# A later wait for a small store, a flipped expert sum, and a reordered last stage with residual sums on GpSimd

### What does this kernel compute?

```python
x = x + recurrence(layernorm(x), ctx, ctx)     # 128 steps: state = tanh(blend @ A.T + inp @ Bm.T); out = state @ Wo.T + bo
x = x + experts24_top2(layernorm(x))           # 24 experts of 128x512x128 with gelu; plus its own input
x = x + cross_attention(layernorm(x), ctx, lens)   # softmax over 128 keys, tanh(concat @ W_out.T + b_out)
# the last block, on x:
h = rmsnorm(x) ; q, k, v = h @ Wq, (h @ Wdown) @ Wup      # 16 heads of width 8
att = softmax(einsum('bthd,btgd->bthg', q, k) / sqrt(8))  # over heads, within one token
x = x + (einsum('bthg,btgd->bthd', att, v) @ Wo + bo)
h2 = rmsnorm(x); gate = softmax(h2 @ Wg + bg)
x = x + einsum('btd,edf,bte->btf', h2, We, gate)          # 8 gated experts, all of them
```

### What does the change do?

Four things are done together.

- GpSimd's wait for the store of the bias rows, and the load behind it, move from iteration `j == -1` to `j == 0` of the first stage's loop, behind the normalisation of tile 2 instead of ahead of it.
- The sum of the four remaining slices of the gated experts was four matmuls of the identity with `wg`. It is now four accumulating transposes of `wg` (`moT` in PSUM), a copy by ScalarE to SBUF, and one transpose back.
- The sum `x + xn` of the last stage is done by GpSimd for sequences 0 to 12 and by VectorE for 13 to 15 (`LATE = 13`).
- All engines' operations of the last stage stand in another order, with other offsets from `i` for some, and other PSUM banks: the qkv result and the scores in bank 0, four small results in bank 1, the head sums in bank 6, their transposes and the output projection in bank 4, the probabilities' transpose and the experts' sum in bank 3. VectorE's loop has 28 iterations instead of 29, ScalarE's 28 instead of 26, GpSimd's 27 instead of 24, TensorE's 27 as before.

```diff
@@ GpSimd, first stage @@
-                if j == -1:
+                if j == 0:
                     pool.wait_ge(st_rows, 16)
                     pool.dma_start(rows, rows_dram).then_inc(st_rows, 16)
@@ GpSimd, last stage @@
-            for i in range(0, B + 8):
+            for i in range(0, B + 11):
...
+                if (t := seq(i - 11)) is not None and t < LATE:
+                    pool.wait_ge(d_xf2, t + 1)
+                    pool.wait_ge(d_h, t + 1)
+                    g.tensor_tensor(x[:, t, :], x[:, t, :], xn[:, t, :], ALU.add).then_inc(d_acc, 1)
@@ ScalarE, last stage @@
+                if (t := seq(i - 12)) is not None:
+                    p = t % 2
+                    act.wait_ge(d_moT, TILES + t + 1)
+                    ge(act, d_moe, t - 1)
+                    s.activation(moT[:, p, :], bank[3][:, 256:384], ACT.Copy).then_inc(d_cmo, 1)
@@ TensorE, last stage @@
-                    for k in range(4):
-                        ins = mm(bank[4][:, 128:256], ident[:], wg[:, p, tcol(k)], start=k == 0, stop=k == 3)
-                    ins.then_inc(d_moe, 1)
...
+                if (t := seq(i - 11)) is not None:
+                    p = t % 2
+                    pe.wait_ge(d_cmo, TILES + t + 1)
+                    ge(pe, d_cpT, upto(t + 9))
+                    ge(pe, d_out, t)
+                    flip(bank[3][:, 128:256], moT[:, p, :]).then_inc(d_moe, 1)
...
+                if (t := seq(i - 10)) is not None:
+                    p = t % 2
+                    pe.wait_ge(d_half, t + 1)
+                    ge(pe, d_cpT, upto(t + 9))
+                    ge(pe, d_out, t)
+                    for k in range(4):
+                        ins = flip(bank[3][:, 256:384], wg[:, p, tcol(k)], start=k == 0)
+                    ins.then_inc(d_moT, 1)
@@ VectorE, last stage @@
-            for i in range(0, B + 13):
+            for i in range(0, B + 12):
...
-                if (t := seq(i - 12)) is not None:
-                    dve.wait_ge(d_xf2, t + 1)
-                    dve.wait_ge(d_h, t + 1)
-                    v.tensor_tensor(x[:, t, :], x[:, t, :], xn[:, t, :], ALU.add).then_inc(d_acc, 1)
...
+                if (t := seq(i - 9)) is not None and t >= LATE:
+                    dve.wait_ge(d_xf2, t + 1)
+                    dve.wait_ge(d_h, t + 1)
+                    acc_ok[t] = own(v.tensor_tensor(x[:, t, :], x[:, t, :], xn[:, t, :], ALU.add))
```

More of the change, by code:

```diff
@@ L171, in build @@
         yg = [room(B * D, 1).rearrange("p u (b d) -> p (u b) d", b=B) for _ in range(2)]
-        xn3, xn3T, pr, pT, t3, hrow, hTd, OT, h2, h2T, junk = (room(D) for _ in range(11))
+        xn3, xn3T, pr, pT, t3, hrow, hTd, OT, h2, h2T, junk, moT = (room(D) for _ in range(12))
         qkv = room(3 * D, 4)
@@ L258, in hd @@
             return ap.rearrange("p (a b) -> p a b", a=a, b=b)
+        LATE = 13
         def seq(i):
@@ L568, in _ @@
             nme3_ok, nme4_ok, nm3_ok, nm4_ok, ssq_ok = ({}, {}, {}, {}, {})
-            for i in range(0, B + 10):
-                if (t := seq(i - 8)) is not None:
+            for i in range(0, B + 12):
+                if (t := seq(i - 1)) is not None:
                     p = t % 2
[L572 to L594, removed]
+                    own.need(nm3_ok[t])
+                    ge(act, d_xn3T, t - 1)
+                    s.activation(xn3[:, p, :], x[:, t, :], ACT.Identity, bias=nm3[:, p, :], scale=r3[:, p, :]).then_inc(d_xn3, 1)
                 if (t := seq(i - 2)) is not None:
@@ L624, in _ @@
                     ge(act, d_pv1, t - 3)
[L625 to L640, removed]
+                    s.activation(qkv[:, t % 4, :], bank[0][:, 0:384], ACT.Copy).then_inc(d_cqkv, 1)
+                if (t := seq(i - 4)) is not None:
                     p = t % 2
@@ L658, in _ @@
                     ins.then_inc(d_wgB, 1)
-                if (t := seq(i - 3)) is not None:
+                if (t := seq(i - 9)) is not None:
                     p = t % 2
[L661 to L666, removed]
-                    p = t % 2
[L668 to L682, removed]
+                    act.wait_ge(d_xf2, t + 1)
+                    ssq_ok[t] = own(s.activation(junk[:, p, :], xn[:, t, :], ACT.Square, accum_out=ssq[:, p, :]))
+                if (t := seq(i - 6)) is not None:
+                    p = t % 2
+                    act.wait_ge(d_S, 2 * t + 2)
+                    ge(act, d_S2, t - 1)
+                    s.activation(ST[:, p, :], bank[6][:, 0:256], ACT.Copy).then_inc(d_cS, 1)
+                if (t := seq(i - 10)) is not None:
                     p = t % 2
@@ L691, in _ @@
                     p = t % 2
+                    act.wait_ge(d_r45, t + 1)
+                    own.need(nme4_ok[t])
+                    ge(act, d_h, t - 1)
+                    ge(act, d_xn, t - 1)
+                    nm4_ok[t] = own(s.activation(nm4[:, p, :], r45[:, p, :], ACT.Copy, scale=nme4[:, p, :]))
+                if (t := seq(i - 9)) is not None:
+                    p = t % 2
+                    own.need(ssq_ok[t])
+                    ge(act, d_r6, t - 1)
+                    s.activation(ve6[:, p, :], ssq[:, p, :], ACT.Identity, bias=rmse[:], scale=1.0 / D).then_inc(d_ssq, 1)
@@ new lines, in _ @@
+                if (t := seq(i - 1)) is not None:
+                    p = t % 2
+                    act.wait_ge(d_xn3T, t + 1)
+                    ge(act, d_o, t - 1)
+                    s.activation(xn3T[:, p, :], bank[1][:, 0:128], ACT.Copy).then_inc(d_cxn3, 1)
+                if (t := seq(i - 4)) is not None:
+                    p = t % 2
+                    own.need(nm4_ok[t])
+                    ge(act, d_hT, t - 1)
+                    s.activation(hrow[:, p, :], x[:, t, :], ACT.Identity, bias=nm4[:, p, 1:2], scale=r45[:, p, 1:2]).then_inc(d_h, 1)
@@ new lines, in _ @@
+                if (t := seq(i - 2)) is not None:
+                    p = t % 2
+                    act.wait_ge(d_rc, t + 1)
+                    s.activation(pr[:, p, :], pr[:, p, :], ACT.Copy, scale=rc1[:, p, :]).then_inc(d_p, 1)
+                if (t := seq(i - 10)) is not None:
+                    p = t % 2
+                    act.wait_ge(d_weA, t + 1)
+                    act.wait_ge(d_gexp, t + 1)
+                    ge(act, d_moe, t - 1)
+                    for e in range(4):
+                        ins = s.activation(wg[:, p, tcol(e)], bank[5][:][:, tcol(e)], ACT.Copy, scale=ge8[:, p, e:e + 1])
+                    ins.then_inc(d_wgA, 1)
@@ L692, in _ @@
+                if (t := seq(i - 5)) is not None:
+                    p = t % 2
                     own.need(nm4_ok[t])
                     s.activation(xn[:, t, :], x[:, t, :], ACT.Identity, bias=nm4[:, p, 0:1], scale=r45[:, p, 0:1]).then_inc(d_xn, 1)
-                if (t := seq(i - 8)) is not None:
+                if (t := seq(i)) is not None:
+                    p = t % 2
+                    act.wait_ge(d_mv3, t + 1)
+                    ge(act, d_xn3, t - 1)
+                    nme3_ok[t] = own(s.activation(nme3[:, p, :], mv3[:, p, 0:1], ACT.Copy, scale=-1.0))
@@ new lines, in _ @@
+                if (t := seq(i - 4)) is not None:
+                    p = t % 2
+                    act.wait_ge(d_hT, t + 1)
+                    ge(act, d_qkv, t - 1)
+                    s.activation(hTd[:, p, :], bank[1][:, 128:256], ACT.Copy).then_inc(d_chT, 1)
+                if (t := seq(i)) is not None:
+                    p = t % 2
+                    act.wait_ge(d_r3, t + 1)
+                    own.need(nme3_ok[t])
+                    ge(act, d_xn3, t - 1)
+                    nm3_ok[t] = own(s.activation(nm3[:, p, :], r3[:, p, :], ACT.Copy, scale=nme3[:, p, :]))
@@ L695, in _ @@
+                if (t := seq(i - 2)) is not None:
+                    p = t % 2
+                    act.wait_ge(d_pT, t + 1)
+                    ge(act, d_o, t - 1)
+                    s.activation(pT[:, p, :], bank[3][:, 0:128], ACT.Copy).then_inc(d_cpT, 1)
+                if (t := seq(i - 9)) is not None:
                     p = t % 2
@@ L921, in _ @@
                     fill(i)
-                if (t := seq(i - 2)) is not None:
+                if (t := seq(i)) is not None:
                     p = t % 2
-                    pe.wait_ge(d_cpT, t + 1)
-                    ge(pe, d_gmax, upto(t - 7))
-                    ge(pe, d_tanh, t)
-                    ge(pe, d_xf2, upto(t - 6))
-                    mm(bank[2][:, 0:128], xn3T[:, p, :], W("Wo1T"), stop=False)
-                    mm(bank[2][:, 0:128], pT[:, p, :], cw2[:, t, :], start=False).then_inc(d_o, 1)
+                    pe.wait_ge(d_xn3, t + 1)
+                    ge(pe, d_chT, upto(t - 4))
+                    ge(pe, d_cxn3, t)
+                    ge(pe, d_gmax, upto(t - 9))
+                    flip(bank[1][:, 0:128], xn3[:, p, :]).then_inc(d_xn3T, 1)
+                    fill(i)
+                if (t := seq(i - 5)) is not None:
+                    p = t % 2
+                    pe.wait_ge(d_cS, t + 1)
```

(143 more changed lines are left out.)

228 lines of the change are left out of this document (49 added, 179 removed).

### What did one profiled run look like?

The page is one execution under the profiler, slowest core; times in us unless marked ns, Lnnn a source line. Parts: engine busy times, 40 slices in busy tenths (PEclk is TensorE's granted clock), DMA queues, the critical chain, the costliest instruction groups (busy, mean ns, idle before and its releaser), DMA issues. The chain is left out here.

```text
span 427.9 us, 10551 instructions
## 1 busy us (share of the span) xinstructions
PE 403.1 (94%) x2829; PEld 323.5 (76%) x2829; DVE 327.4 (77%) x1278; ACT 244.2 (57%) x987; POOL 227.3 (53%) x283
## 2 busy tenths in 40 slices
PE   6799999999998599999999998999899999999996
PEld 2477777777765298999999994477778888888873
DVE  6566777777756468788778753589999999999973
ACT  2223333333332365556556561776798888888775
POOL 4113555555547654585755552467776577544020
PEclk9859999999999999999999999999999999999999
DMA  7703454545462443343222215100000000000000
GB/s 246 178 2 105 137 210 146 206 147 208 143 225 82 111 103 89 83 149 100 67 75 66 75 45 160 50 2 1 2 2 7 8 8 8 14 10 6 15 15 25
DMA packets 25662, 35.64 MB, mean 83 GB/s; under 512 B 4558, under 2 KB 18484, under 8 KB 25348
## 3 DMA queue, kind: packets, MB, share of 16 engines
q1 hardware_dynamic: 20996, 26.04, 20.4%
q0 software_dynamic: 3504, 7.48, 5.4%
q10 hardware_dynamic: 1104, 1.45, 1.0%
HBM read 25.53 MB, written 9.42 MB: 82 GB/s over the span
## 5 line engine op out<-in xcount | busy, mean ns | idle before, releaser
L558 ACT ACTIVATE rT<-bank,wbuf 128x128 f32<-128x128 f32 x220 | 62.8, 369 | 48.0 <-PE bank L710 48.0
L710 PE MATMUL bank<-lower,onesb 128*128 128x512 bf16 x256 | 84.5, 395 | 2.8 <-POOL lower L372 2.2
L844 PE MATMUL bank<-ident,wx 128*128 128x128 f32 x608 | 80.0, 274 | 3.7 <-ACT wx L681 1.1
L446 POOL DMA_INDIRECT said<-tiles_a,rows_y x55 | 60.6, 1101 | 41.9 <-DVE rows_y L1170 31.4
L844 PEld LDWEIGHTS bank<-ident,wx 128*128 128x128 f32 x608 | 68.9, 141 | 17.8 <-issue 7.9
L509 ACT ACTIVATE sT<-bank 128x16 f32<-128x16 f32 x128 | 23.6, 184 | 78.4 <-PE bank L710 78.3
L710 PE MATMUL bank<-wbuf,rT 128*128 128x128 f32 x440 | 58.3, 275 | 0.6 <-ACT rT L558 0.6
L710 PE MATMUL bank<-tiles_a,wbuf 128*128 128x128 f32 x440 | 58.4, 276 | 0.3 <-DVE tiles_a L1168 0.3
L710 PEld LDWEIGHTS bank<-gs,wpk 128*128 128x128 f32 x256 | 40.4, 198 | 18.4 <-DVE gs L1051 14.3
L710 PEld LDWEIGHTS bank<-wbuf,rT 128*128 128x128 f32 x440 | 53.5, 192 | 0.9 <-ACT rT L558 0.9
L710 PEld LDWEIGHTS bank<-tiles_a,wbuf 128*128 128x128 f32 x440 | 53.4, 192 | 0.6 <-DVE tiles_a L1168 0.5
(11 more groups left out here) (226 smaller groups left out, 830.5 us busy)
## 6 DMA issues: line engine op xcount, KB each, us to landing
wx<-in_wx SPq DMA_DIRECT2D x12, 1028.0 KB
xin<-lists SPq DMA_DIRECT2D x55, 64.5 KB
wx<-in_b SPq DMA_DIRECT2D x1, 1536.0 KB
ctxT<-in_ctxT SPq DMA_DIRECT2D x1, 1024.0 KB, 7.5
res_dram<-x SPq DMA_DIRECT2D x16, 64.0 KB
x<-res_dram POOLq DMA_DIRECT2D x1, 1024.0 KB, 5.4
out<-x SPq DMA_DIRECT2D x16, 64.0 KB, 1.5
said<-tiles_a,rows_y POOLq DMA_INDIRECT x55
```

The costliest lines, as they stand in the source:

```text
L446: pool.indirect_dma_start(said[:, :], bass.IndirectOffsetOnAxis(ap=rows_y[:, o % 8:o % 8 + 1], axis=0), yS[:, o % 4, :], None).then_inc(st ...
L558: ins = s.activation(hT[:, j % 2, tcol(c)], bank[2 + j % 2][:, tcol(c)], ACT.Gelu, bias=wbuf[:, j % 3, W_B1 + c:W_B1 + c + 1])
L710: return nc.tensor.matmul(o, l, r, start=start, stop=stop, skip_group_check=True)
L844: return nc.tensor.matmul(o, i, ident[:], start=start, stop=True, is_transpose=True, skip_group_check=True)
```

### What were the times without the change?

| | before |
|---|---|
| median of 3 runs | 430.88 us |
| the profiled execution's own time | 429.55 us |
| its span in the profile | 427.9 us |
| PE busy | 403.1 us (94%) |
| DVE busy | 327.4 us (77%) |
| ACT busy | 244.2 us (57%) |
| POOL busy | 227.3 us (53%) |
| mean granted TensorE clock | 0.983 |
| last stage's first and last DVE operation start | 264.2 and 425.6 us |

### Faster or slower?

The edit saved 0.52% of the run time.

The changed kernel took 427.48 us (median of 20 runs, 425.93 to 430.30), the kernel before 430.60 us in the same comparison (20 runs, 427.64 to 433.42). The ratio is 0.9948 (95% interval 0.9927 to 0.9968), or 2.2 us less (1.4 to 3.1). The forecast was 4.9 us less.

A forecast was written before the change was run, and what follows sets the result against it. The recurrence was taken to set the first stage's pace, VectorE's instructions the last stage's price. 430.9 - 3.0 (first stage) - 1.0 (last) = 426.9 us; likeliest put at 426.0, range 421.5 to 429.6.

The forecast's parts named there:

- 0.9 had no term of their own: Whole kernel: the terms sum to 426.9 us, but the likeliest case was put at 426.0, as the order suited freed VectorE.
- The hole in front of step 6: First stage, between the tanh of steps 5 and 6: moving GpSimd's wait behind tile 2's normalisation should remove 2.3 us.
- Most of the low stretch: First stage, TensorE at clock 0.50 from 20 to 30 us: about ten steps at 0.15 us less, 1.5 us.
- TensorE had been idle just before the clock fell: First stage: the ground given for expecting most of the low-clock stretch to go too, 1.5 us.
- The rows' load: First stage: the bias rows' load may now hold TensorE at the first tile's output, up to 0.8 us back.
- VectorE's relief: Last stage: thirteen of sixteen residual sums leave VectorE, each 0.2 us of its own share, 2.6 us less.
- The new order: Last stage: the new order removes some waits and makes others, counted as nothing.
- The flipped sum: Last stage's drain: added ScalarE copy and engine hop cost about 0.4 us for each of the last four sequences, 1.6 us.
- The rival that had GpSimd delay both normalisations and the new copy fill ScalarE: Last stage: each of sixteen sequences takes 0.4 us more, time 434 us; chance of slower 0.09.

### Why the gain was half of the forecast

The direction was right, the size was not: the time fell by 2.2 us (ratio 0.9948, 0.9927 to 0.9968) and not by 4.9. Of the 4.9 us, 3.0 were to come from the first stage, 1.0 from the last, and 0.9 had no term of their own. The main cause of what was gained is the last stage, 163.69 to 162.53 us, and that is shown: with the last stage changed alone it was 162.5 us again and the kernel took 0.9969 of before (0.9943 to 0.9996). The moved wait alone gave 0.9984 (0.9958 to 1.001), which may be nothing. The main cause of the shortfall is the first stage, and there TensorE's clock, whose low stretch the change did not remove.

**The hole in front of step 6 was taken as 2.3 us; it was 1.7 us in the profiles before and after, and 0.8 us at full clock.** The forecast subtracted a plain step of 0.94 us from the 3.26 us between the tanh of steps 5 and 6. (Most full-clock steps of that trace are 0.88 us; the two ahead of the hole are 0.95 and 0.94.) But step 6 waits for tile 2 in any case, and VectorE's own program reaches tile 2 only at 16.95 us, 2.7 us after GpSimd has its value ready (13.71 plus 0.57 us). So 1.56 us between the steps is what remains. A part of the old 3.26 was the clock too: from tile 2's transpose to the tanh took 1.18 us before (18.57 to 19.75) and 0.72 after (17.33 to 18.05). A part was chance: in another profile of the same first stage the store of the bias rows was done 0.81 us earlier and the steps were 2.80 us apart. With TensorE kept busy so that the clock stayed at 1.00 in both, moving the wait brought step 6 from 18.96 to 18.17 us; the kernel's time does not show these 0.8 us (423.46 us with the wait in its old place, 424.25 with it moved, the intervals of the ratios overlapping).

**Most of the low stretch was to go with the hole, for 1.5 us; it stayed.** The step that failed is "TensorE had been idle just before the clock fell": that was read as the cause. With the last stage changed alone, so with the first stage of the kernel before, the clock fell at about 16.4 us, ahead of the hole that begins at 16.96 us: a filling matmul at 16.37 us took 0.59 us instead of 0.38, and the longest time that TensorE had been idle in the microsecond before was 0.34 us. In the changed kernel the granted clock was 0.50 from 20 to 30 us and 0.53 from 30 to 40, and its median over 20 runs was 0.973 against 0.976 over 29 runs of the kernel before. With the idle time of step 5 alone filled by three more matmuls the four runs ranged from 0.969 to 0.997. With a second filling matmul in each of the first 16 steps (four in step 5), so that PE was busy 9.13 of 10 us from 10 to 20 us instead of 7.61, the clock was 0.988 to 0.995, the stretch from step 7 to step 24 took 16.13 us instead of 21.18, and the kernel took 424.25 us, 0.9883 of before (0.9858 to 0.9908). So it is shown that more work for TensorE in these steps keeps the clock up, and that taking the hole away is not enough. How the price is shared between the idle time of step 5 and the other steps stays open: with step 5 alone filled the ratio was 0.9875 (0.982 to 0.9929), no worse than with all 16 steps filled. The Trainium skill, in "TensorE: Matmul & The Clock Gate", section "What's actually happening", says that the gate is set by how busy TensorE has been recently; this trace agrees in kind, with the clock at 1.00 in the kernel with all 16 steps filled and 0.50 in the changed one from 20 to 30 us. Why the low stretch then lasts, with PE busy 9.70 of 10 us in it, and for a different time in each profile, is not shown.

**The rows' load was to hold TensorE, up to 0.8 us back.** That was right in kind: where the kernel before had no wait, the changed one waits 0.19 us for that load, and one run with the idle time of step 5 filled 0.72 us. At full clock it gave back about 0.2 us: the lead of 0.79 us at step 6 was 0.60 us at step 9.

**VectorE's relief was taken as 2.6 us for the whole stage; it holds only in its first part.** The price of 0.2 us for each of thirteen sums was right where VectorE sets the pace: in the kernel before the operation behind a sum starts 0.19 us after it (332.98 and 333.17 us), and a sequence takes 8.69 us instead of 8.86 (starts of the first and fourth gated sums, VectorE's last operation of each sequence: 327.59 and 353.67 against 327.98 and 354.57). Up to the fourth gated sum the stage is 2.1 us shorter (90.36 to 88.30 us), with the flip or without. What failed is the premise that VectorE's instructions are the price everywhere. From the fourth gated sum to the eleventh, once no new sequences enter, TensorE was busy for all of the 54.15 us before, and VectorE for 52.39. Over the stage VectorE's busy time fell by 1.7 us only.

**The new order was counted as nothing; with the moved sums it cost 2.5 us behind the fourth gated sum.** This shows in the kernel that has the new order and the moved sums but the old, unflipped sum: from the fourth gated sum to the eleventh it took 54.79 us against 54.15 before, and from there to the last 18.72 against 16.87. Its last stage was 164.1 us, 0.4 us more than before and not 2.6 less, and the kernel took 1.0003 of before (0.9975 to 1.003). No run has the new order without the moved sums, so which of the two costs the 2.5 us is open.

**The flipped sum (transposes in place of matmuls with the identity, and a copy by ScalarE) was to cost 1.6 us; it earns 1.6.** In the drain, from the eleventh gated sum to the last, it did cost 1.3 us (20.05 against 18.72), near the forecast. What the forecast left out is TensorE's saved work, where TensorE has no gap: with the flip its busy time in the stage is 152.0 us and without it 155.8, and from the fourth gated sum to the eleventh the flip earned 3.0 us (51.82 against 54.79). So the forecast's 1.0 us for the stage, measured 1.2, came out near by errors that cancelled, which is luck.

**The rival that had GpSimd delay both normalisations and the new copy fill ScalarE** did not come: it made the last stage 6.4 us longer, and it became shorter. GpSimd's residual sum took 725 ns, against 441 ns for a sum of that shape in the first stage, but the list of VectorE's waits has none for GpSimd, and ScalarE was busy for 131.4 of 162.5 us. The Trainium skill, in "SBUF — State Buffer", section "SBUF: two separate sides", calls the port pair of the two engines an exclusive lock; the stretch from 441 to 725 ns fits it, while VectorE's products kept their length (1217 and 1208 ns after, 1214 and 1208 before). No run takes the sharing away, so this is argued and not shown.

Open stays why the stretch between the first and the last stage, with untouched code, takes 131.3 to 133.3 us in the eight profiles. It is as large as the effects in question. It may be the reason that two runs of the changed kernel at the same clock of 0.973 differ by 2 us (427.48 and 429.51), but only one of the two has a profile.

### What carries over to other kernels?

Idle time just ahead of a fall of the clock need not be its cause: look at how full TensorE is over all of the steps before, and test it by filling them, which is one line. Here that was worth about as much (0.9948 to 0.9883 of the kernel before) as the whole change (1 to 0.9948). A wait's price is not its length but the distance to what ends last without it, here VectorE's own place in its program. And a stage that fills and drains has more than one limit: read each part of it, since an engine that is not the bottleneck in the middle can set the pace near the end.

### What did the runs show of the hardware?

The same kernel is granted a different clock from run to run: 29 runs of the kernel before had means of 0.963 to 0.988 and times of 427.9 to 431.8 us, the lower clock with the longer time (0.988 with 427.90, 0.967 with 430.72 to 431.77). The low stretch of the first stage ended at 31 us in one profile and at 40 us in another with the same first stage. In the six profiles that have one it began between 16.4 and 21.6 us and lasted about 14 to 31 us (worked out from the granted clock in windows of 1 and 2 us). In the kernel before and the changed one PE was busy for 9.83 and 9.70 of the 10 us from 20 to 30 us, in the middle of it. The kernels whose first 16 steps were filled had a spread of 0.8 us (423.90 to 424.71, 6 runs) and 1.4 us (4 runs).

A store of 1.6 KB that GpSimd issued at 7.17 us was seen to be done 9.1 us later in the kernel before, while the loads of the inputs kept the DMA engines at shares of 0.58 to 1.64 in the windows of 1 us between 10 and 18 us.
